# Attention block on eight cores: v computed with tokens on partitions for two head pairs at a time, and GpSimd waiting for the attention rows' low parts in the last pair

## The chip, the cores and the metric

One Trainium2 chip. The kernel runs on 8 cores, each with one image of the batch; the cores don't exchange anything. The time is device microseconds of the slowest core. Engines: PE (TensorE, matmuls; PEld are its weight loads), DVE (VectorE), ACT (ScalarE), POOL (GpSimd), SP (SyncE, which issues all DMAs here).

## The reference

For one image: 1024 tokens, 768 channels, 12 heads of 64 channels. Group normalisation over 32 groups, q, k and v, rotary embedding of q and k, softmax attention, output projection, residual.

```python
g = _gn(x)                                   # 32 groups, no scale
qkv = jnp.einsum('bnc,cd->bnd', g.reshape(B, N, C), qkv_w) + qkv_b
q, k, v = qkv.reshape(B, N, 3, nh, hd).transpose(2, 0, 3, 1, 4)
q, k = _apply_rope_cat(q, rope), _apply_rope_cat(k, rope)
attn = jax.nn.softmax(jnp.einsum('bhqd,bhkd->bhqk', q * SCALE, k), axis=-1)
out = jnp.einsum('bhqk,bhkd->bhqd', attn, v).transpose(0, 2, 1, 3).reshape(B, H, W, C)
y = x + jnp.einsum('bhwc,cd->bhwd', out, proj_w) + proj_b
```

## The kernel before

Every operand of a matmul is kept as a high part (fp32r) and a low part (what is left), and a product takes three matmuls: high by high, high by low, low by high. Heads go in six pairs of two, so that a pair fills 128 partitions. For one pair, q, k and v are each 18 matmuls (6 channel tiles by 3 kinds) for each half of 512 tokens: weights of 128 columns are stationary, 512 tokens move (`product`, L987 to L996, helper `project`). So the result stands with channels on partitions. q and k stay so. v is needed with tokens on partitions, as weights of the value matmuls: ACT copies the sums with the bias into raw_v (`evacuate`, L625), PE transposes raw_v in 8 blocks per head (`transpose_v`, L1039 and L1041), ACT copies the high part into vs (`v_hi`, L643), and DVE takes the low part (`v_lo`, L818). All these jobs, and the output products later, share one PSUM bank, bx, one after another in the order X_ORDER; a job waits on x_free until the one before is out of the bank.

A pair's attention is 32 tiles: two heads, two halves of queries, eight key blocks of 128; eight tiles are a unit. In tile i, PE makes the scores of tile i + 2 (`scores`, L1058, L1059), row maxima products ("max" jobs into by, L1101, read by DVE, L825), matmuls that turn four columns of negated maxima into a row ("row" jobs, L1107), the X jobs that the plan names for that tile, and the values of tile i (`values`, L1071 and L1077). ACT takes the exponential twice (L611 high, L612 full), DVE the low part (L804), GpSimd adds the high parts up for the softmax sum (`add_up`, L523, L528, the fold L536) and takes the low part of the sum (L541). DVE joins the results of a unit (L837, L839), and GpSimd scales them with the reciprocals (L552).

The order on PE is written out by hand: X_PLAN says which products of the next pair (and which transposes) are made in which tile; pair 0 has a plan of its own, the last pair only a transpose. q of pair 1 is made ahead of pair 0, beside the first maxima. Weights come through one buffer, w_raw: SP loads (`load_w`), ACT makes w_hi (L591), DVE w_lo (L793), in the tiles of SPLIT_W. w_hi and w_lo have two places: q and v share place 0, k has place 1. Rotary embedding: SP copies rotated rows into rot, GpSimd multiplies (L508, L509), DVE adds (L810) and takes low parts (L814).

In the last pair, ACT and GpSimd also split the output weights wp (L760, L571, tiles 0, 2 and 8), and ACT and DVE split the finished attention rows of pairs 0 to 3 in tiles 1, 3, 4 and 6 (`split_att` L681, `att_low` L856). From tile 6 on PE makes output products of those pairs (`out_part`, L1014), which DVE adds to the residual (L864). After the last tile, products of the last two pairs follow: `tail_early` with pair 4, `tail_late` with pair 5. The low part of the last rows' first half is GpSimd's (L584), that of the second half DVE's (L856).

Each engine works through its own queue in order; semaphores join them.

## Time and profile before

| | us |
|---|---|
| median of 3 runs (529.68 to 530.87) | 529.73 |
| the profiled execution | 531.23 |
| its span on the slowest core, first to last instruction | 529.5 |
| spans of the eight cores | 525.3 to 529.5 |
| busy in the span: PE / DVE / POOL / ACT | 477.8 / 420.1 / 360.4 / 348.7 |
| start, until PE's first product | 22.9 |
| values of pair 0 begin | 69.2 |
| values of the last pair begin | 416.4 |
| last values of the last pair | 508.8 |

Busy time counts instructions as the profiler records them. Matmuls overlap: one of 512 columns is recorded as about 0.39 us. A pair lasts from its first value matmul (L1071) to that of the next. The profile is one execution on the slowest core.

### The profile page before, as it was taken

Reading aid. Unit: us, or ns where it says so; the run is one execution under the profiler, and the core shown is the slowest. Engines: PE = TensorE matmul, PEld = TensorE weight load, DVE = VectorE, ACT = ScalarE, POOL = GpSimd, SP = SyncE. Lnnn points to the kernel's source line nnn. Section 1 sums busy time; section 2 is a strip of 40 time slices with the busy share of each in tenths; the row PEclk is TensorE's granted clock in tenths of the full one; section 3 lists DMA queues with packets and bytes.
Section 4 is the critical chain, followed back from the end, with each engine's and each line's share of the span. In section 5 each row is a group of like instructions: output and inputs, shape, how many; then the busy total and the mean of one; then the engine's idle time right before and its main releaser. Section 6 shows DMA issues by size and latency. Waiting matters only on the chain.

```text
span 529.5 us, 7023 instructions; the slowest of 8 cores (525.3 to 529.5 us)
## 1 busy us (share of the span) xinstructions
PE 477.8 (90%) x2086; PEld 371.6 (70%) x2086; DVE 420.1 (79%) x625; ACT 348.7 (66%) x606; POOL 360.4 (68%) x271
## 2 busy tenths in 40 slices
PE   0399999989999999999899999999999728999997
PEld 0288578666887777887778877788777416877785
DVE  5666579988788988779888898878898798575665
ACT  0442368878778687877788697777877928454630
POOL 5100039997769998698998599986989964535620
PEclk9999999999999999999999999999999958999999
DMA  8626721330622335214324235062145632200006
GB/s 208 199 59 141 177 71 30 81 81 21 151 70 71 87 74 121 79 40 121 71 61 110 71 89 121 21 150 70 42 107 172 132 127 107 72 4 1 20 12 238
DMA packets 24229, 48.72 MB, mean 92 GB/s; under 512 B 9344, under 2 KB 9344, under 8 KB 24192
## 3 DMA queue, kind: packets, MB, share of 16 engines
q1 hardware_dynamic: 24192, 48.28, 35.3%
q8 instruction: 17, 0.28, 0.2%
q14 instruction: 20, 0.16, 0.1%
HBM read 19.80 MB, written 3.19 MB: 43 GB/s over the span
## 4 chain that ended last, share of the span: by engine, by line
PE 66%; DVE 12%; issue 9%; ACT 8%; DMA 3%; POOL 1%; SPq 1%; ACTq 0%; DVEq 0%; POOLq 0%
PE bx L996 16%; PE by L1101 7%; PE bx L1014 7%; PE u L1077 6%; PE st L1058 6%; PE st L1059 6%; PE u L1071 6%; PE st L996 4%; DVE maxes L825 3%; DMA att<-xT 2%; ACT st L612 2%; DVE p_lo L804 2%; DVE raw_k L810 2%; PE by L1107 2%; PE st L1014 2%
## 5 line engine op out<-in xcount | busy, mean ns | idle before, releaser
L611 ACT ACTIVATE p_hi<-st 128x512 fp32r<-128x512 f32 x192 | 114.9, 598 | 86.7 <-PE st L1059 84.5
L804 DVE TENSOR_TENSOR p_lo<-st,p_hi 128x512 fp32r<-128x512 f32 x192 | 130.7, 683 | 22.6 <-ACT st L612 21.8
L528 POOL TENSOR_TENSOR acc<-acc,p_hi 128x512 f32<-128x512 f32 x92 | 126.5, 1396 | 27.8 <-ACT p_hi L611 23.1
L825 DVE TENSOR_REDUCE maxes<-by 128x1 f32<-128x512 f32 x192 | 124.7, 683 | 25.3 <-PE by L1101 25.2
L612 ACT ACTIVATE st<-st 128x512 f32<-128x512 f32 x192 | 114.5, 596 | 0.0
L523 POOL TENSOR_TENSOR acc<-p_hi 128x512 f32<-128x512 f32 x46 | 62.9, 1386 | 49.3 <-ACT p_hi L611 49.3
L1077 PE MATMUL u<-p_lo,vs 128*128 128x512 f32 x192 | 77.9, 406 | 5.2 <-DVE p_lo L804 3.7
L1071 PE MATMUL u<-p_hi,vs 128*128 128x512 f32 x192 | 77.7, 405 | 1.5 <-issue 1.5
L1058 PE MATMUL st<-qa,ka 128*128 128x512 f32 x192 | 76.2, 397 | 2.6 <-ACT qb L649 2.6
L1101 PE MATMUL by<-ka,qa 128*128 128x512 f32 x184 | 65.2, 408 | 13.6 <-DVE maxes L825 13.1
L1059 PE MATMUL st<-qb,kb 128*128 128x512 f32 x192 | 75.7, 394 | 0.0
L996 PE MATMUL bx<-xn_hi,w_hi 128*128 128x512 f32 x174 | 68.5, 394 | 0.2 <-DVE w_lo L793 0.2
L996 PE MATMUL bx<-xn_lo,w_hi 128*128 128x512 f32 x174 | 68.3, 392 | 0.0
L996 PE MATMUL bx<-xn_hi,w_lo 128*128 128x512 f32 x174 | 68.2, 392 | 0.0
L1101 PEld LDWEIGHTS by<-ka,qa 128*128 128x128 f32 x184 | 35.0, 190 | 28.5 <-DVE maxes L825 20.8
L1077 PEld LDWEIGHTS u<-p_lo,vs 128*128 128x128 f32 x192 | 36.7, 191 | 18.4 <-DVE p_lo L804 7.6
L541 POOL TENSOR_TENSOR sum_lo<-acc_sum,sum_hi 128x512 fp32r<-128x512 f32 x23 | 31.1, 1351 | 22.1 <-ACT sum_hi L677 21.8
L1058 PEld LDWEIGHTS st<-qa,ka 128*128 128x128 f32 x192 | 36.4, 190 | 11.8 <-issue 4.7
L1071 PEld LDWEIGHTS u<-p_hi,vs 128*128 128x128 f32 x192 | 36.6, 191 | 9.6 <-issue 3.2
L1059 PEld LDWEIGHTS st<-qb,kb 128*128 128x128 f32 x192 | 36.4, 189 | 8.0
L996 PEld LDWEIGHTS bx<-xn_hi,w_hi 128*128 128x128 f32 x174 | 32.7, 188 | 8.6 <-ACT raw_k L625 0.7
L996 PEld LDWEIGHTS bx<-xn_hi,w_lo 128*128 128x128 f32 x174 | 32.7, 188 | 7.1
(211 smaller groups left out, 802.8 us busy)
## 6 DMA issues: line engine op xcount, KB each, us to landing
w_raw<-wqkv SPq DMA_DIRECT2D x16, 384.0 KB, 3.7
ka<-k_hi SPq DMA_DIRECT2D x24, 256.0 KB, 4.3
att<-xT SPq DMA_DIRECT2D x6, 512.0 KB, 9.4
...
```

What stands on the lines that cost most here:

```text
L523: m = g.tensor_tensor(acc[:, j], p_hi[:, j], p_hi[:, 2 + j], ALU.add)
L528: m = g.tensor_tensor(acc[:, j], acc[:, j], p_hi[:, 2 * r + j], ALU.add)
L611: a.activation(p_hi[:, k], st[:, n % ST], ACT.Exp, scale=SCALE).then_inc(hi_done, 1)
L612: a.activation(st[:, n % ST], st[:, n % ST], ACT.Exp, scale=SCALE).then_inc(exp_done, 1)
L804: v.tensor_tensor(p_lo[:, n % (KT // 2)], st[:, n % ST], p_hi[:, i % KT], ALU.subtract).then_inc(lo_done, 1)
L825: v.tensor_reduce(maxes[:, i // 2, i % 2:i % 2 + 1], by[:, bank], AX.X, ALU.max, negate=True).then_inc(y_free[bank], 1)
L996: return t_.matmul(bank, wt[:, t * P:t * P + P], xt[:, t * N + half * Q:t * N + half * Q + Q], start=i == 0, stop=i == PROD - 1)
L1058: t_.matmul(st[:, n % ST], ka[h][:, key], qa[h][:, qs], start=True, stop=False)
L1059: t_.matmul(st[:, n % ST], kb[h][:, key], qb[h][:, qs], start=False, stop=True).then_inc(st_done, 1)
L1071: t_.matmul(u1[:], vs[h][:, k, 0:2 * D], p_hi[:, k], start=k == 0, stop=k == KT - 1)
L1077: t_.matmul(u2[:], vs[h][:, k, D:3 * D], p_lo[:, n % (KT // 2)], start=k == 0, stop=k == KT - 1).then_inc(pv_done, 1)
L1101: m = t_.matmul(by[:, bank], queries[:, qt * P:qt * P + P], keys[:, kh * Q:kh * Q + Q], start=True, stop=True)
```

## The change

v is no longer made with channels on partitions and transposed. xn is the stationary operand, 128 tokens at a time, and the weights of two pairs (four heads, 256 columns) move: `v_product`. For two pairs there are four jobs of 36 matmuls, each for two token blocks, and each job fills bx; `v_hi` and `v_lo` take it straight into vs, which now has five slots for heads. v's bias is left out there and is added to the attention rows when these are split (`split_att`, `att_low`). v of pairs 0 and 1 is made ahead of pair 0, in place of v of pair 0 and q of pair 1.

Pairs come in two kinds. Pairs 0, 2 and 4 (light) make q and k of the next pair and q of the one after, where there is one; pairs 1 and 3 (heavy) make k of the next pair and v of the next two. raw_q has two buffers. Weights of v use places 0 and 1, those of q and k. SPLIT_W and the orders of loads, rotations and splits on SP, ACT and DVE follow.

In the last pair GpSimd waits, ahead of its additions in tiles 1, 3, 5 and 7, for DVE to have finished the low parts of attention rows 0, 1, 2 and 3. The low part of the last rows' first half goes from GpSimd to DVE. The fold writes into acc itself.

```diff
-X_PLAN = {
-    0: [("q", 0, 11)], 1: [("q", 0, 2)], 2: [("q", 0, 2)], 3: [("q", 0, 3)], 4: [("tr", 0, 1)],
-    6: [("q", 1, 5)], 7: [("q", 1, 2)], 8: [("q", 1, 11)], 9: [("k", 0, 2)], 10: [("k", 0, 9)],
-    11: [("k", 0, 4)], 12: [("k", 0, 3)], 13: [("k", 1, 3)], 14: [("k", 1, 7)], 16: [("k", 1, 8)],
-    17: [("v", 0, 2)], 20: [("v", 0, 9)], 21: [("v", 0, 7)], 24: [("v", 1, 13)], 25: [("v", 1, 2)],
-    26: [("v", 1, 3)], 29: [("tr", 1, 0)],
+LIGHT_X_PLAN = {
+    0: [("q", 1, 0, 11)], 1: [("q", 1, 0, 2)], 2: [("q", 1, 0, 2)], 3: [("q", 1, 0, 3)],
+    5: [("q", 1, 1, 3)], 6: [("q", 1, 1, 5)], 7: [("q", 1, 1, 2)], 8: [("q", 1, 1, 8)], 9: [("k", 1, 0, 2)],
+    10: [("k", 1, 0, 9)], 11: [("k", 1, 0, 4)], 12: [("k", 1, 0, 3)], 13: [("k", 1, 1, 3)], 14: [("k", 1, 1, 7)],
+    16: [("k", 1, 1, 8)], 17: [("q", 2, 0, 2)], 20: [("q", 2, 0, 9)], 21: [("q", 2, 0, 7)], 22: [("q", 2, 1, 2)],
+    24: [("q", 2, 1, 11)], 25: [("q", 2, 1, 2)], 26: [("q", 2, 1, 3)],
 }
-FIRST_X_PLAN = {
-    0: [("k", 0, 9)], 1: [("k", 0, 3)], 2: [("k", 0, 1)], 3: [("k", 0, 5)], 4: [("tr", 0, 1)], 6: [("k", 1, 6)],
-    8: [("k", 1, 12)], 9: [("v", 0, 2)], 10: [("v", 0, 2)], 12: [("v", 0, 4)], 13: [("v", 0, 2)],
-    16: [("v", 0, 8)], 18: [("v", 1, 1)], 19: [("v", 1, 4)], 20: [("v", 1, 1)], 21: [("v", 1, 3)],
-    22: [("v", 1, 3)], 24: [("v", 1, 6)], 29: [("tr", 1, 0)],
+HEAVY_X_PLAN = {
+    0: [("k", 1, 0, 11)], 1: [("k", 1, 0, 2)], 2: [("k", 1, 0, 2)], 3: [("k", 1, 0, 3)], 4: [("k", 1, 1, 5)],
+    5: [("k", 1, 1, 3)], 6: [("k", 1, 1, 3)], 7: [("k", 1, 1, 2)], 8: [("k", 1, 1, 5)],
+    10: [("v", 1, 0, 14)], 11: [("v", 1, 0, 6)], 12: [("v", 1, 0, 4)], 13: [("v", 1, 0, 5)], 14: [("v", 1, 0, 7)],
+    16: [("v", 1, 1, 16)], 17: [("v", 1, 1, 5)], 18: [("v", 1, 1, 10)], 19: [("v", 1, 1, 5)],
+    21: [("v", 1, 2, 13)], 22: [("v", 1, 2, 10)], 23: [("v", 1, 2, 5)], 24: [("v", 1, 2, 8)],
+    26: [("v", 1, 3, 7)], 27: [("v", 1, 3, 7)], 28: [("v", 1, 3, 7)], 29: [("v", 1, 3, 5)], 30: [("v", 1, 3, 10)],
 }
-LAST_X_PLAN = {0: [("tr", 0, 1)]}
+def is_heavy(pair):
+    return pair % 2 == 1 and pair < LAST
 def x_plan(pair):
-    return LAST_X_PLAN if pair == LAST else X_PLAN if pair else FIRST_X_PLAN
-def transposes(pair):
-    return {i: (pair + j[1], j[2]) for i, jobs in x_plan(pair).items() for j in jobs if j[0] == "tr"}
+    plan = {} if pair == LAST else HEAVY_X_PLAN if is_heavy(pair) else LIGHT_X_PLAN
+    left = {i: [j for j in jobs if pair + j[1] < PAIRS] for i, jobs in plan.items()}
+    return {i: jobs for i, jobs in left.items() if jobs}
...
+SPLIT_W = {
+    0: {10: ("q", 2), 19: ("k", 2), 28: ("v", 2)}, 1: {9: ("v", 3), 31: ("q", 3)},
+    2: {4: ("k", 3), 10: ("q", 4), 19: ("k", 4), 28: ("v", 4)}, 3: {9: ("v", 5), 31: ("q", 5)}, 4: {4: ("k", 5)}, 5: {},
+}
+LIGHT_ROPE = {7: [("q", 0)], 8: [("q", 1)], 14: [("k", 0), ("k", 1)]}
+HEAVY_ROPE = {5: [("q", 0)], 8: [("q", 1)], 14: [("k", 0), ("k", 1)]}
+LIGHT_ROPE_ADD = {10: [("q", 0)], 11: [("q", 1)], 19: [("k", 0), ("k", 1)]}
+HEAVY_ROPE_ADD = {8: [("q", 0)], 11: [("q", 1)], 19: [("k", 0), ("k", 1)]}
...
+GIVE_WAY = {1: 1, 3: 2, 5: 3, 7: 4}
...
+def w_buf(o, e):
+    return {"q": 0, "k": 1, "v": e % 2}[o]
+def last_use(o, e):
+    return (o, e - e % 2, 3) if o == "v" else (o, e, 1)
+def w_before(o, e):
+    return max((j for j in W_ORDER[:W_AT[o, e]] if w_buf(*j) == w_buf(o, e) and j not in (("v", 0), ("v", 1))),
+               key=lambda j: W_AT[j])
+V_JOBS, V_HEADS, V_SLOTS = 4, 4, 5
+def v_base(e):
+    return 1 if e // 2 == 1 else 0
+def v_slot(e, h):
+    if e == 1:
+        return 1 - h
+    return v_base(e) + 2 * (e % 2) + h if e > 1 else 2 + h
...
+        acc_sum = acc[:, 0]
...
-                if nxt:
-                    if p:
-                        load_w("k", e)
-                    load_w("v", e)
-                else:
...
+                elif is_heavy(p):
+                    load_w("v", p + 2)
+                elif p:
+                    load_w("k", e)
...
+                elif not is_heavy(p):
+                    rotate(e, "q", 0)
+                    if p + 2 < PAIRS:
+                        load_w("q", p + 2)
+                    rotate(e, "q", 1)
...
+                    if not is_heavy(p) and p + 2 < PAIRS:
+                        load_w("k", p + 2)
                     rotate(e, "k", 0)
                 sums_to_columns(p * UNITS)
                 if nxt:
                     rotate(e, "k", 1)
+                    if is_heavy(p):
+                        load_w("q", p + 2)
                     sp.wait_ge(st_done, p * TILES + TILES // 2)
                     spread(e, 0, "q")
-                if nxt:
                     spread(e, 0, "k")
+                    if not is_heavy(p) and p + 2 < PAIRS:
+                        load_w("v", p + 2)
...
+                if not is_heavy(p) and p + 2 < PAIRS:
+                    for half in range(HALVES):
+                        rotate(p + 2, "q", half)
...
                 for i in range(TILES):
                     if i % KT == 1 and p * UNITS + i // KT:
                         split_sum(p * UNITS + i // KT - 1)
+                    if p == LAST and i in GIVE_WAY:
+                        pool.wait_ge(attlo_done, 2 * GIVE_WAY[i])
                     if i % 2 and i + 1 < TILES and p * UNITS + (i + 1) // KT < LAST_UNIT:
                         add_up(p, i + 1)
                     if p == LAST:
...
-            pool.wait_ge(atthi_done, 2 * LAST + 1)
-            g.tensor_tensor(att_lo(LAST, 0), att[:, LAST, 0:Q], att_hi(LAST, 0), ALU.subtract).then_inc(lastlo_done, 1)
...
+            def split_next(o, e):
+                act.wait_ge(w_load, 16 + 16 * (W_AT[o, e] - START_W))
+                free = w_before(o, e)
+                if free[1] == 0:
+                    act.wait_ge(first_done, "qk".index(free[0]) + 1)
                 else:
-                    act.wait_ge(x_done, X_AT[free] + 1)
-                split_w(o, e, w_raw[:], w_hi[:, W_BUF[o] * C:W_BUF[o] * C + C])
+                    act.wait_ge(x_done, X_AT[last_use(*free)] + 1)
+                split_w(o, e, w_raw[:], w_both(o, e, 0))
...
-            def v_hi(e, h):
-                act.wait_ge(x_done, X_AT["tr", e, h] + 1)
+                a.copy(hi[o][:], raw(o, e)[:]).then_inc(qkhi_done[o], 1)
+            def v_hi(e, j):
                 if e:
-                    act.wait_ge(pv_done, (e - 1) * TILES + (h + 1) * TILES // 2)
-                a.copy(vs[h][:, :, D:2 * D], bx[:].rearrange("p (t d) -> p t d", d=D)).then_inc(vhi_done, 1)
+                    act.wait_ge(x_done, X_AT["v", e, j] + 1)
+                    act.wait_ge(pv_done, (e - 1) * TILES + KT + 2 * j + 2)
+                else:
+                    act.wait_ge(first_v_done, j + 1)
+                bank = bx[:] if e else first_v_banks[j]
+                a.copy(v_part(e, j, 0), bank.rearrange("p (t s d) -> p t s d", t=2, s=V_HEADS)).then_inc(vhi_done, 1)
...
-                    a.copy(att_hi(t, half), att[:, t, half * Q:half * Q + Q]).then_inc(atthi_done, 1)
+                    a.activation(att_hi(t, half), att[:, t, half * Q:half * Q + Q], ACT.Identity,
+                                 bias=bias[:, t, 2:3]).then_inc(atthi_done, 1)
...
+            def v_lo(e, j):
+                dve.wait_ge(vhi_done, e // 2 * V_JOBS + j + 1)
+                bank, free = (bx[:], x_free) if e else (first_v_banks[j], first_v_free)
+                v.tensor_tensor(v_part(e, j, 1), bank.rearrange("p (t s d) -> p t s d", t=2, s=V_HEADS),
+                                v_part(e, j, 0), ALU.subtract).then_inc(free, 1)
...
-                    v.tensor_tensor(att_lo(t, half), att[:, t, half * Q:half * Q + Q], att_hi(t, half),
-                                    ALU.subtract).then_inc(attlo_done, 1)
+                    v.scalar_tensor_tensor(att_lo(t, half), att[:, t, half * Q:half * Q + Q], bias[:, t, 2:3],
+                                           att_hi(t, half), ALU.add, ALU.subtract).then_inc(attlo_done, 1)
...
-            att_low(LAST, [1])
+            att_low(LAST)
...
+            def v_product(e, i, j, bank):
+                token, n = 2 * j + i // PROD, i % PROD
+                t, kind = divmod(n, 3)
+                xt, low = ((xn_hi, 0), (xn_hi, 1), (xn_lo, 0))[kind]
+                at = i // PROD * V_HEADS * D
+                return t_.matmul(bank[:, at:at + V_HEADS * D], xt[:, t * N + token * P:t * N + token * P + P],
+                                 w_pairs(e, low)[:, :, t * P:t * P + P], start=n == 0, stop=n == PROD - 1)
...
+                        pe.wait_ge(x_free, X_AT[o, e, part])
+                        pe.wait_ge(wlo_done, W_AT[o, e + (o == "v")] + 1)
+                    m = v_product(e, i, part, bx[:]) if o == "v" else product(o, e, i, part, bx[:])
+                    if i == (2 * PROD if o == "v" else PROD) - 1:
...
-            def transpose_v(e, h):
-                pe.wait_ge(x_free, X_AT["tr", e, h])
-                if e == 0:
-                    pe.wait_ge(first_free, 3 * HALVES)
-                else:
-                    pe.wait_ge(x_free, X_AT["v", e, 1] + 1)
-                part = slice(h * D, h * D + D)
-                t_.matmul(bx[:, 0:D], raw["v"][part, 0:P], ident[part, part], start=True, stop=True)
-                for t in range(1, KT):
-                    m = t_.transpose(bx[:, t * D:t * D + D], raw["v"][part, t * P:t * P + P], ident[part, part])
-                m.then_inc(x_done, 1)
...
+            pe.wait_ge(wlo_done, W_AT["v", 1] + 1)
+            for j in range(V_JOBS):
+                if j >= 2:
+                    pe.wait_ge(first_free, j - 1)
+                for i in range(2 * PROD):
+                    if j == V_JOBS - 1 and i % 8 == 4:
+                        for job in Y_ORDER[i // 8 * 2:i // 8 * 2 + 2]:
+                            y_job(job)
+                    m = v_product(0, i, j, first_v_banks[j])
+                m.then_inc(first_v_done, 1)
             y_job(Y_ORDER[8])
-            pe.wait_ge(ahead_free, HALVES)
+            pe.wait_ge(first_free, 2 * HALVES)
+            pe.wait_ge(first_v_free, V_JOBS)
...
-                pe.wait_ge(*((lastlo_done, 1), (attlo_done, 2 * LAST + 1))[half])
+                pe.wait_ge(attlo_done, 2 * LAST + half + 1)
```

The two heads of pair 1 stand in swapped slots of vs, and the host swaps the columns of that pair's v weights to match.

## Rows read from the trace of the kernel before

**Rows 1.** Windows by pair: from:to, length, busy PE PEld DVE ACT POOL, clock, DMA share, GB/s.

```profile
69.23:135.49 66.26, 62.73 (x275) 47.02 (x274) 57.02 (x88) 51.64 (x92) 55.65 (x41) 1.00 0.24 59
135.49:206.38 70.89, 69.42 (x311) 54.11 (x310) 60.17 (x92) 55.24 (x97) 60.10 (x44) 1.00 0.35 84
...
347.30:416.41 69.11, 67.21 (x309) 52.84 (x308) 57.46 (x90) 53.61 (x95) 60.08 (x45) 1.00 0.39 101
416.41:449.57 33.16, 18.89 (x66) 13.36 (x67) 31.01 (x34) 21.35 (x38) 21.69 (x15) 0.78 0.44 132
```

**Rows 2.** Timeline, two successive products: start us, us, engine, line, operation, out<-in, count.

```profile
67.63 0.39 PE L996 MATMUL bx<-xn_hi,w_lo 128*128 128x512 f32 x1
...
67.86 0.39 PE L996 MATMUL bx<-xn_hi,w_hi 128*128 128x512 f32 x1
```

**Rows 3.** Page part 5 (busy us, mean ns; idle before), subtraction of p; timeline, wp.

```profile
L804 DVE TENSOR_TENSOR p_lo<-st,p_hi 128x512 fp32r<-128x512 f32 x192 | 130.7, 683 | 22.6 <-ACT st L612 21.8
...
418.79 1.83 POOL L571 TENSOR_TENSOR xn_lo<-w_raw,xn_hi 128x768 fp32r<-128x768 f32 x1
```

**Rows 4.** Timeline, first unit of the last pair; last line from pair 2.

```profile
422.05 10.56 DVE L856 TENSOR_TENSOR w_hi<-att,xn_hi 128x512 fp32r<-128x512 f32 x1
...
422.38 1.27 POOL L541 TENSOR_TENSOR sum_lo<-acc_sum,sum_hi 128x512 fp32r<-128x512 f32 x1
...
429.58 2.48 POOL L528 TENSOR_TENSOR acc<-acc,p_hi 128x512 f32<-128x512 f32 x2
...
433.87 1.39 PE L1101 MATMUL by<-ka,qa 128*128 128x512 f32 x2 [10.88 <-DVE maxes L825]
...
249.93 3.48 DVE L810 TENSOR_TENSOR raw_k<-raw_k,rot 128x512 f32<-128x512 f32 x2
```

**Rows 5.** Timeline, pair 0, tile 4: before and after one head's transposes.

```profile
76.16 0.39 PE L1059 MATMUL st<-qb,kb 128*128 128x512 f32 x1
...
77.28 0.52 PEld L1107 LDWEIGHTS by<-ident_r,neg_m 128*128 128x128 f32 x4
```

**Rows 6.** Timeline, pair 1, tiles 9 and 13; last line: line 793, min/median/max ns.

```profile
153.11 0.39 PE L1058 MATMUL st<-qa,ka 128*128 128x512 f32 x1
...
154.77 0.61 ACT L677 CAST sum_hi<-acc_sum 128x512 fp32r<-128x512 f32 x1
...
165.09 0.94 ACT L591 ACTIVATE w_hi<-w_raw,rstd 128x768 fp32r<-128x768 f32 x1
...
166.06 2.07 DVE L793 SCALAR_TENSOR_TENSOR w_lo<-w_raw,rstd,w_hi 128x768 fp32r<-128x768 f32 x1 [0.88 <-ACT w_hi L591]
...
L793 DVE SCALAR_TENSOR_TENSOR w_lo<-w_raw,rstd,w_hi x16: 1008/1512/2066, 22.8 to 377.8; 128x768 fp32r<-128x768 f32 x16
```

**Rows 7.** Timeline ahead of pair 0: maxima, their minimum, loads of the row matmuls.

```profile
59.66 2.57 DVE L825 TENSOR_REDUCE maxes<-by 128x1 f32<-128x512 f32 x4
...
62.26 0.16 DVE L832 TENSOR_REDUCE neg_m<-maxes 128x4 fp32r<-128x8 f32 x1
...
63.35 0.52 PEld L1107 LDWEIGHTS by<-ident_r,neg_m 128*128 128x128 f32 x4
```

**Rows 8.** Timeline and windows, the last pair's first unit and its end.

```profile
415.63 0.68 DVE L837 TENSOR_TENSOR t<-u,t 64x512 f32<-64x512 f32 x1
...
446.78 0.73 DVE L864 SCALAR_TENSOR_TENSOR sin<-bx,bias_p,sin 128x512 f32<-128x512 f32 x1
...
447.57 0.50 PE L1014 MATMUL bx<-xn_hi 128*128 128x512 f32 x1 [1.83 <-DVE sin L864]
...
445.00:450.00 5.00, 3.17 (x12) 2.15 (x11) 4.97 (x8) 3.61 (x6) 2.10 (x3) 0.85 0.70 277
450.00:455.00 5.00, 5.00 (x19) 3.95 (x18) 2.81 (x6) 2.05 (x4) 3.42 (x3) 0.81 0.44 144
```

**Rows 9.** Timeline of the end: the last scaling, the first late product.

```profile
514.02 0.87 DVE L974 TENSOR_TENSOR att<-acc_sum,acc 64x256 f32<-64x256 f32 x2
...
514.84 0.39 PE L1014 MATMUL bx<-qb,xn_hi 128*128 128x512 f32 x1
```

More of the change, by code:

```diff
@@ L725, in _ @@
             for p in range(PAIRS):
-                e, nxt, made, turned_v = p + 1, p < LAST, evacuations(p), transposes(p)
-                splits = SPLIT_W if p else FIRST_SPLIT_W
+                e, nxt, made, splits = p + 1, p < LAST, evacuations(p), SPLIT_W[p]
                 for i in range(TILES):
@@ L921, in _ @@
             for p in range(PAIRS):
-                e, nxt, turned_v = p + 1, p < LAST, transposes(p)
-                splits = SPLIT_W if p else FIRST_SPLIT_W
+                e, nxt, made, splits = p + 1, p < LAST, evacuations(p), SPLIT_W[p]
                 for i in range(TILES):
@@ L926, in _ @@
                         unit_sum(p * UNITS + i // KT - 1)
-                    if i in turned_v:
-                        v_lo(*turned_v[i])
+                    if i in made and made[i][0] == "v":
+                        v_lo(*made[i][1:])
                     for j in y_jobs_at(p, i):
```

273 lines of the change are left out of this document (120 added, 153 removed).

## The prediction

> **What bounds the kernel now.** I read the page's first part, then the busy time of each engine pair by pair, then waits, then the timeline wherever a wait was long. PE is the busiest engine (90% of the span). Pairs 1 to 4 take 70.89, 71.24, 69.68 and 69.11 us, mean 70.23, with PE busy for 97 to 98% of it; DVE has 10 us to spare, ACT 15 [rows 1]. So inside the pairs a microsecond of PE work counts. How much it counts is seen in pair 0, which makes 36 products fewer. Successive 512-column products start 0.23 us apart [rows 2], so 36 are 8.3 us, but pair 0 is only 4.0 us shorter (66.26, [rows 1]): about half is taken up by other waits. Close to full load the rate must be higher; I take three quarters as the **rate** at which PE time turns into span, ends one half and one.
>
> The last pair is different. Its first unit (eight key tiles) takes 33.16 us with PE busy for 18.89 [rows 1]. One DVE instruction there, the first low part of the attention rows, lasts 10.56 us, where such a subtraction takes 0.68 [rows 3]; it ends 0.55 us after GpSimd comes to rest at 432.06, and PE then had waited 10.88 us [rows 4]. I call this the hang.
>
> **The change, part by part.**
>
> 1. *Transposes gone.* At tile 4 the matmul before them starts at 76.16, the next could start at 76.39, and the row matmuls behind the transposes start at 77.28 [rows 5]: 0.89 us for one head. Eleven of the twelve groups lie in the pairs: 9.8 us of PE time, at the rate -7.3 (ends -4.9 and -9.8). ACT's two raw v copies per pair go too, worth nothing by themselves, because ACT is not the bound.
>
> 2. *v products of 256 columns.* 216 products of 512 become 432 of 256, each with its own weight load. No row shows this size. Lower end: half of 0.23, nothing extra. Upper end: four row matmuls of 128 columns have their loads within 0.52 us, 0.19 for the last, so 0.11 apart [rows 5]; a line from 0.11 at 128 columns to 0.23 at 512 gives 0.15 at 256, that is +0.07 us per old product. I take 0.123: the time above pure streaming at 512 columns (0.23 less 512 columns at 2.4 GHz, 0.016) is added to 256 columns at that clock. This is nearest to the 512-column row, the load being 128 columns in both. It costs +0.016 per old product: 144 of them in pairs 1 and 3 make +2.3, at the rate +1.7; 72 ahead of the pairs make +1.1 (in term 6). Upper ends: +10 and +5.
> The Trainium skill (Perfetto Trace Analysis, Identifying the Most-Contended Engine) judges TensorE's headroom by the busy share of weight loads; by that reading loads of 0.19 us could not follow closer than 0.19, and the change would cost some 33 us. The trace speaks against it: the four loads above lie 0.11 apart while each is recorded as 0.19 [rows 5].
>
> 3. *Work moved between pairs.* Pair 0 now makes 108 (old) products instead of 72, pair 4 makes 72 instead of 108, the rest keep 108; ahead of the pairs 144 stay 144. Pair 0 then costs about 4.0 more and pair 4 about 4.0 less [rows 1]: zero, ends -2 and +2.
>
> 4. *Weight splits just before use.* Buffers of v are now those of q and k. In pairs 1 and 3 the second v weights are split at tile 9, because k uses the buffer until tile 8, and v starts at tile 10; the next q is split at tile 31, because v uses its buffer until tile 30, and q starts at tile 0. Before, 3 to 4 tiles lay between. Count from the scores of such a tile: ACT starts rounding the sum 1.66 us later (153.11 to 154.77) and is free 0.6 after that; w_hi then takes until w_lo starts, 0.97 (165.09 to 166.06); w_lo lasts 1.01 at the least and 2.07 at the most, where GpSimd is in the way [rows 6]. That is 4.2 to 5.2 us. PE has 9 matmuls ahead of the product, 9 x 0.23 = 2.1. The gap is 2.1 to 3.1; the tile 31 case has no rounding but 8 matmuls, 1.8 against 3.7 to 4.7, much the same. Four gaps of 2.6 are 10.4, at the rate +7.8. Ends 0 (all taken up by existing slack) and +12.4. Queued behind PE's wait are the values and next scores, and so ACT and DVE.
> The loads and q rotations that SP issues earlier than before hide behind whole units of 16 us; their queue neighbours, the copies of sums to columns, wait for later work anyway. The one extra start load (384 KB) is covered, since rope's tables are not the last to be waited for there.
>
> 5. *The last pair.* GpSimd now waits at tiles 1, 3, 5 and 7 until DVE has made attention rows 0, 1, 2 and 3. Behind the wait stand its additions, wp's low parts and the fold; ACT's exponentials of the next unit wait for the additions, and PE's output products for wp's low parts. DVE's own work up to the first output part is 8 subtractions of p and 8 of attention rows, 0.68 each [rows 3], 10 maxima of 0.64 (four take 2.57, [rows 7]), the unit's sums 1.36 (two of 0.68, [rows 8]) and a minimum of 0.16 [rows 7]: 18.8 us. GpSimd's instructions are 2.48 for two additions [rows 4] and 1.83 for one part of wp [rows 3]. Walking both queues, DVE arrives four times while GpSimd is at work (wp and sum_lo until 423.65, then wp, then additions twice) and loses 2.4, 1.9, 1.7 and 1.6: 7.6. From 415.63 on, the output part then starts at 442.0, against 446.78 [rows 8]: -4.8. The products after it ran partly at the lower clock, after 1.83 us of PE idle in a half-busy stretch: the granted clock is 0.85 at 445 to 450 and 0.81 at 450 to 455 [rows 8], so for about 1.5 + 1.9 us it was at the lower of its two levels, 1.2 GHz, where a matmul takes up to twice as long; some 1.5 us are lost, which now come back. Together -6.3. Ends: -2, if the clock falls again in this half-busy unit; -11, if all of the hang's 9.9 excess and the clock come back.
> The fused form of the subtraction (with v's bias) costs nothing more: w_lo, fused too, takes 1.01 for 768 columns [rows 6], in proportion 0.68 for 512.
>
> 6. *Before the first scores.* The third v_lo (0.68, as the subtraction of p, which also reads PSUM and SBUF [rows 3]) stands between the maxima, so the minimum, at 62.26 now, comes 0.7 later; the row matmuls no longer wait for transposes until 63.35 [rows 7], 0.9 earlier. With the +1.1 of term 2, partly beside DVE's maxima: +0.5, ends -1 and +5.
>
> 7. *The end.* The first half's low part of the last rows goes from GpSimd to DVE, behind the last scaling, which ends at 514.89. It is ready at 514.89 + 0.69 = 515.58; PE wants it at 514.84 [rows 9]: +0.75, ends 0 and +1.3.
>
> Folding into acc itself adds no wait: sum_lo already stands ahead of the next additions in GpSimd's queue.
>
> **Sum.** -7.3 + 1.7 + 0 + 7.8 - 6.3 + 0.5 + 0.75 = -2.85. The profiled execution took 531.23 (span 529.5 and 1.7 around it), 1.5 above the median of the runs. So 528.4 for such an execution, and on the median 529.73 - 2.85 = **526.9**.
>
> **The rivals.**
> *A, the splits hide.* If PE arrives late at tiles 10 and 0 anyhow, term 4 is zero: 519.1. For it: PE waits for DVE's maxima now and then; against it: PE's 98% [rows 1]. 0.20.
> *B, the whole hang comes back.* Term 5 at -11: 522.2. 0.10.
> *C, 256 columns cost 0.15.* 0.054 more per old product: 72 x 0.054 = 3.9 ahead of the pairs and 144 x 0.054 x 0.75 = 5.8 in them: 536.6, slower. The row matmuls speak for it, the 512-column pitch against. 0.08.
> *D, slower by the clock.* The gaps of term 4 may bring the clock down, as 1.83 us of idle did at 447.57 [rows 8]. The low stretch there cost 1.5, so four cost 6.0: 532.9. It decides if a gap of 2 us suffices in a full stretch; against it, only a half-busy stretch shows it. 0.13.
> *E, the wait misses its cause, slower.* Elsewhere DVE waits for the rest of one GpSimd instruction only: two instructions of 0.68 take 3.48 together at 249.93 [rows 4]. A wait through eight would then have another cause than the shared access, GpSimd's rest would not cure it, and term 5 is zero: 533.2. Against it: the hang ends just as GpSimd rests [rows 4]. 0.09.
> The Trainium skill (SBUF — State Buffer, Who interferes with whom) says that the one that starts first keeps the shared ports for its whole instruction and the other is blocked until then; by that rule DVE would have had its turn at 422.4, and E would hold. The 10.56 us do not agree with it [rows 4].
>
> **How the numbers follow.** The forecast has 0.40, with its own range 521 to 532 (terms 4 and 5 at their nearer ends). Within 0.3%, about what a measurement of this kernel can tell from no change, means 528.1 to 531.3. Of the forecast 0.24 falls below, 0.12 inside, 0.04 above; A and B fall below, C, D and E mostly above (0.02 inside). Faster 0.54, same 0.14, slower 0.32. The range 516 to 534.5 leaves out C, the lower part of A and the upper part of D and E, about 0.2.
>
> **What would show it.** Right: no transposes; v products 0.12 to 0.13 apart; PE gaps of 2 to 3 us, released by DVE's w_lo, at tiles 10 of pairs 1 and 3 and tiles 0 of pairs 2 and 4; a first unit of the last pair of 26 to 28 us, with no attention low part above 3 us; a gap below 1 us in the output tail. Wrong: v products 0.15 or more apart (C), no such gaps (A), clock below 1 inside pairs 1 to 4 (D), a low part still near 10 us (E).

## The result and the profile after

The changed kernel takes 556.22 us (median of four runs, 555.61 to 557.12), the kernel before 529.73 in the same measurement: a ratio of 1.0494 (95% interval 1.0470 to 1.0519). Here and below, runs in which the cores of a die went at a lower clock throughout are left out of the medians. Forecast were 526.9 and a range up to 534.5. The change is slower by 26.5 us, and the prediction was wrong.

Windows by pair of the changed kernel, the counterpart of [rows 1] (from:to, length, busy PE PEld DVE ACT POOL, clock, DMA share, GB/s); the last line is the first unit of the last pair:

```profile
69.70:143.30 73.60, 69.11 (x291) 54.17 (x290) 59.69 (x85) 52.86 (x93) 55.65 (x41) 0.95 0.30 71
143.30:224.30 81.00, 72.57 (x366) 59.10 (x365) 59.46 (x95) 52.90 (x94) 59.05 (x45) 0.96 0.33 75
224.30:298.10 73.80, 68.55 (x293) 53.88 (x292) 60.65 (x88) 54.90 (x96) 59.48 (x44) 0.98 0.31 80
298.10:378.90 80.80, 72.38 (x365) 59.51 (x364) 59.13 (x95) 52.99 (x94) 58.93 (x45) 0.96 0.31 71
378.90:446.20 67.30, 59.87 (x246) 45.48 (x244) 53.95 (x84) 50.16 (x90) 56.33 (x42) 0.95 0.34 87
446.20:474.70 28.50, 19.41 (x66) 13.06 (x67) 28.16 (x33) 21.70 (x37) 23.48 (x17) 0.92 0.57 164
```

Lengths from the first value matmul of one pair to that of the next give the whole account:

| us | pair 0 | 1 | 2 | 3 | 4 | last pair, first unit |
|---|---|---|---|---|---|---|
| before | 66.26 | 70.89 | 71.24 | 69.68 | 69.11 | 33.2 |
| after | 73.66 | 80.96 | 73.84 | 80.82 | 67.32 | 28.4 |
| difference | +7.4 | +10.1 | +2.6 | +11.1 | -1.8 | -4.7 |

With +0.4 ahead of the pairs and +0.8 behind that unit this is +25.9, the difference of the spans of the two profiled cores (555.4 and 529.5). So the loss sits in pairs 0 to 3, the heavy ones (1 and 3) above all. PE, busy for 98% of pair 1 before, now is for 90%, and the granted clock, 1.00 in every pair before, is below 1 in every pair. Pairs 0 to 3 together are 31.2 longer. PE's gaps above 0.3 us in them grow from 6.6 to 24.2, that is 17.6; outside these gaps 10.7 of full clock are missing (none before); 2.9 are left for PE's own work.

What PE waited for, from the waits view (out, line, releaser: us in total, times, longest us). In the kernel before PE waited 0.2 us in all for w_lo, 0.7 for neg_m and not once for raw_q from ACT:

```profile
PE bx L1049 <- ACT raw_q L681: 7.2, 2, 3.8
PE bx L1058 <- DVE w_lo L844: 4.4, 2, 2.2
PE bx L1049 <- DVE w_lo L844: 3.6, 2, 1.8
PE by L1155 <- DVE neg_m L883: 6.4, 6, 2.0
```

*The hand-off gaps.* Timeline of tile 10 in pair 1 (start us, us, engine, line, operation, idle before it): w_lo ends at 165.02, and PE has stood since 162.98; its weight load starts again at 165.13.

```profile
162.61 0.94 ACT L652 ACTIVATE w_hi<-w_raw,rstd 128x768 fp32r<-128x768 f32 x1
163.58 1.44 DVE L844 SCALAR_TENSOR_TENSOR w_lo<-w_raw,rstd,w_hi 128x768 fp32r<-128x768 f32 x1
165.16 0.36 PE L1058 MATMUL bx<-w_hi,xn_hi 128*128 128x256 f32 x1 [2.18 <-DVE w_lo L844]
```

This gap, 2.15 us, was forecast at 2.1 to 3.1. Windows of one microsecond show what came behind it (columns as above):

```profile
163.00:164.00 1.00, 0.00 (x0) 0.00 (x0) 1.00 (x3) 1.00 (x3) 1.00 (x1) 1.00 0.00 0
165.00:166.00 1.00, 0.84 (x7) 0.87 (x8) 1.00 (x3) 0.00 (x0) 1.00 (x1) 1.00 0.00 0
166.00:167.00 1.00, 1.00 (x7) 1.00 (x7) 0.22 (x1) 0.00 (x0) 1.00 (x2) 0.60 0.00 0
168.00:169.00 1.00, 1.00 (x4) 0.81 (x3) 0.00 (x0) 0.00 (x0) 0.00 (x0) 0.50 0.00 0
169.00:170.00 1.00, 1.00 (x5) 0.76 (x5) 0.20 (x1) 0.61 (x2) 0.00 (x0) 0.69 0.00 0
170.00:171.00 1.00, 1.00 (x8) 0.92 (x8) 1.00 (x2) 0.48 (x1) 0.93 (x1) 1.00 0.00 0
```

The granted clock goes to 0.50, the lower of the two levels (1.2 GHz), while PE is full. From 166 to 170 it is 0.60, 0.50, 0.50 and 0.69: 0.40 + 0.50 + 0.50 + 0.31 = 1.7 us of full clock are missing. The gap at tile 0 of pair 2 (218.28 to 220.06) is followed by another 1.7. With two smaller waits for maxima (0.84 and 0.65) and one of 1.92 ahead of the row matmuls of tile 20, idle PE in pair 1 is 2.15 + 0.84 + 1.92 + 0.65 + 1.78 = 7.3 us. Add 3.4 of clock: 10.7, for a pair that is 10.1 longer and whose PE work is somewhat less. The wait at tile 20, which the prediction had not seen, is this row:

```profile
191.47 0.63 PE L1155 MATMUL by<-ident_r,neg_m 128*128 128x128 f32 x4 [1.96 <-DVE neg_m L883]
```

The old plan had nine products of v at tile 20, between the last maxima and the rows; the heavy plan has none.

*The stall of the light pairs.* Timeline of pair 0, tiles 19 to 23:

```profile
111.69 2.05 DVE L844 SCALAR_TENSOR_TENSOR w_lo<-w_raw,rstd,w_hi 128x768 fp32r<-128x768 f32 x1
113.67 3.47 DVE L860 TENSOR_TENSOR raw_k<-raw_k,rot 128x512 f32<-128x512 f32 x2
117.17 1.04 ACT L692 CAST k_hi<-raw_k 128x1024 fp32r<-128x1024 f32 x1 [3.88 <-DVE raw_k L860]
119.25 0.68 ACT L681 ACTIVATE raw_q<-bx,bias 128x512 f32<-128x512 f32 x1
119.98 0.80 PE L1049 MATMUL bx<-xn_hi,w_hi 128*128 128x512 f32 x1 [3.79 <-ACT raw_q L681]
```

The split of the next k's weights stands at tile 19, in front of k's rope additions. ACT, whose queue holds the rounding of k ahead of the evacuation of q, waits 3.88 us for them, and PE 3.79 us for the bank. At 120 to 125 the granted clock is 0.50.

### The profile page after: what moved, and what is told of

Read it like the earlier page. It is cut to its first block, busy times and chain, and to the rows that moved or that the text cites. A ratio compares the mean times of both kernels' runs of the same rounds, so it can differ in the third digit from the quotient of the medians.

```text
span 555.4 us, 7213 instructions; the slowest of 8 cores (550.7 to 555.4 us)
## 1 busy us (share of the span) xinstructions
PE 484.6 (87%) x2194; PEld 385.0 (69%) x2194; DVE 418.9 (75%) x625; ACT 342.4 (62%) x594; POOL 351.9 (63%) x270
## 4 chain that ended last, share of the span: by engine, by line
PE 64%; DVE 15%; ACT 8%; issue 7%; DMA 3%; POOL 2%; SPq 1%; ACTq 0%; DVEq 0%; POOLq 0%
PE bx L1049 13%; PE bx L1076 6%; PE st L1106 6%; PE u L1125 6%; PE u L1119 6%; PE st L1107 6%; PE by L1149 6%; PE bx L1058 5%; DVE maxes L876 5%; PE st L1049 3%; DVE p_lo L853 2%; ACT st L672 2%; DMA att<-xT 2%; PE by L1155 2%; PE u L1058 2%
## 5 line engine op out<-in xcount | busy, mean ns | idle before, releaser
L589 POOL TENSOR_TENSOR acc<-acc,p_hi 128x512 f32<-128x512 f32 x92 | 122.2, 1349 | 34.5 <-ACT p_hi L671 29.5
L1119 PE MATMUL u<-p_hi,vs 128*128 128x512 f32 x192 | 79.5, 414 | 3.0 <-DVE t L888 3.0
L1106 PE MATMUL st<-qa,ka 128*128 128x512 f32 x192 | 78.4, 408 | 2.6 <-ACT qb L709 1.7
L1107 PE MATMUL st<-qb,kb 128*128 128x512 f32 x192 | 78.1, 407 | 0.0
L1049 PE MATMUL bx<-xn_hi,w_hi 128*128 128x512 f32 x126 | 51.4, 408 | 10.8 <-ACT raw_q L681 7.2
L602 POOL TENSOR_TENSOR sum_lo<-acc,sum_hi 128x512 fp32r<-128x512 f32 x23 | 31.3, 1360 | 41.9 <-ACT sum_hi L737 41.8
L1049 PE MATMUL bx<-xn_lo,w_hi 128*128 128x512 f32 x126 | 50.5, 401 | 0.0
L1049 PE MATMUL bx<-xn_hi,w_lo 128*128 128x512 f32 x126 | 50.0, 397 | 0.0
L1049 PEld LDWEIGHTS bx<-xn_hi,w_hi 128*128 128x128 f32 x126 | 24.3, 193 | 18.7 <-ACT raw_q L681 8.1
L613 POOL TENSOR_TENSOR att<-att,recip_b 64x512 f32<-64x512 f32 x23 | 29.8, 1313 | 8.9 <-DMA recip_b<-reciprocals 8.6
## 6 DMA issues: line engine op xcount, KB each, us to landing
att<-xT SPq DMA_DIRECT2D x6, 512.0 KB, 10.5
```

The lines of the kernel that those rows point to most:

```text
L589: m = g.tensor_tensor(acc[:, j], acc[:, j], p_hi[:, 2 * r + j], ALU.add)
L1049: return t_.matmul(bank, wt[:, t * P:t * P + P], xt[:, t * N + half * Q:t * N + half * Q + Q], start=i == 0, stop=i == PROD - 1)
L1106: t_.matmul(st[:, n % ST], ka[h][:, key], qa[h][:, qs], start=True, stop=False)
L1107: t_.matmul(st[:, n % ST], kb[h][:, key], qb[h][:, qs], start=False, stop=True).then_inc(st_done, 1)
L1119: t_.matmul(u1[:], vs[:, v_slot(p, h), k, 0:2 * D], p_hi[:, k], start=k == 0, stop=k == KT - 1)
```

## Experiments

**Each suspected cause by itself.** Four versions of the changed kernel. The first fills the four gaps with work that nobody uses:

```diff
                         pe.wait_ge(x_free, X_AT[o, e, part])
+                        if (o, e, part) in (("v", 2, 0), ("v", 4, 0), ("q", 3, 0), ("q", 5, 0)):
+                            for _ in range(9):
+                                t_.matmul(bx[:], xn_hi[:, 0:P], xn_hi[:, 0:Q], start=True, stop=True)
                         pe.wait_ge(wlo_done, W_AT[o, e + (o == "v")] + 1)
```

> The changed kernel, with nine more 512-column products (about 9 x 0.228 = 2.05 us, their result is written over) on PE in each of the four gaps in front of the first product that waits for its weights' low part (tile 10 of pairs 1 and 3, tile 0 of pairs 2 and 4). Theory: the idle stretch is what brings PE's granted clock down, and each gap costs its own 2 us and then about 3.4 us at 0.5, that is 1.7 us more. Then the gaps stay as long as they are but are busy, the low stretches behind them are gone, and the time falls by 4 x 1.7 = 7 us, to about 549. Rival: the clock falls for another reason (the load of the pair, whatever PE does in the gap): low stretches and time stay, 556 within 1.5 us. Second rival: the low stretch lies beside slack and costs nothing: clock back at 1.0, time at 556.

Measured: 552.1, 4.1 less, for 7 expected. The low stretches behind the filled gaps are gone, and the missing clock of pairs 0 to 3 falls from 11.8 to 8.4, but in each heavy pair one came behind the 1.92 us wait at tile 20 (here 184.88 to 186.80):

```profile
185.00:186.00 1.00, 0.00 (x0) 0.00 (x0) 1.00 (x3) 1.00 (x2) 1.00 (x1) 1.00 0.00 0
187.00:188.00 1.00, 1.00 (x6) 0.90 (x6) 1.00 (x2) 0.38 (x1) 1.00 (x2) 0.60 0.00 0
188.00:189.00 1.00, 1.00 (x4) 0.81 (x3) 1.00 (x2) 0.20 (x1) 1.00 (x1) 0.50 0.00 0
```

So the idle stretch is what precedes the lower clock, and the clock has a price of its own: 3.4 us of it came back with 4.1 us of time. When the gap in front is filled, the lower clock can come behind the next idle stretch.

Next, the light pairs' split behind the rope additions:

```diff
-    0: {10: ("q", 2), 19: ("k", 2), 28: ("v", 2)}, ...
-    2: {4: ("k", 3), 10: ("q", 4), 19: ("k", 4), 28: ("v", 4)}, ...
+    0: {10: ("q", 2), 22: ("k", 2), 28: ("v", 2)}, ...
+    2: {4: ("k", 3), 10: ("q", 4), 22: ("k", 4), 28: ("v", 4)}, ...
```

> The changed kernel with the second k weights of pairs 0 and 2 split at tile 22 in place of 19; they are needed only at the next pair's tile 0. Theory: in the third unit of these pairs DVE's w_lo at tile 19 stands in front of the two k rope additions, so ACT's rounding of k at tile 20 starts late and holds back the evacuation of the q half made ahead, and PE waits 3.8 us for the bank, then runs some 5 us at the lower clock. With the split behind the additions the third units of pairs 0 and 2 go from 23.6 and 22.3 to about 18, and the time falls by 9 to 10 us, to about 546.5. Rival: the bank is wanted too early whatever DVE does, because the second half of the q made ahead starts at tile 22, one tile after the first half ends: PE still waits 2 us or more there, and the time falls by less than 3 us.

Measured: 548.7, 7.5 less. The third units of pairs 0 and 2 fall to 18.0 and 18.4. The waits view has 1.9 us for this wait where the changed kernel had 7.2:

```profile
PE bx L1049 <- ACT raw_q L681: 1.9, 2, 1.0
```

The cause is shown; the gain is about four fifths of what was expected.

Then the heavy pairs' splits a tile earlier (tiles 8 and 30 for 9 and 31), alone and with the light ones':

> The changed kernel with the second v weights of pairs 1 and 3 split at tile 8 in place of 9 and the q weights behind them at tile 30 in place of 31, in each case right behind ACT's reading of the last product that used the buffer. Theory: each split is a tile (2 us) earlier, so the four gaps of about 2 us shrink to 0 to 0.5 us and the clock has no cause to fall behind them; at 2.0 + 1.7 each that is -15 us, about 541. Rival: w_lo is not late because of its place but waits for its raw weights or for work in front of it on ACT and DVE: the gaps stay above 1 us and the time falls by less than 5 us. Second rival: PE's next wait, for DVE's maxima, takes the place of these, -8 us or less although the gaps are gone.

> Both moves of the splits together (tile 22 for k of pairs 0 and 2, tiles 8 and 30 for v and q of pairs 1 and 3). Theory: the two causes are independent, so the gains add: -9.7 - 15, about 531, level with the kernel before. By the prediction's other terms with every split hidden it would be 520 (530.3 - 7.3 + 1.7 - 6.3 + 0.5 + 0.85). If it stays near 531, about 10 us are lost to something that neither names: the saved transposes do not shorten the pairs, or other waits are left inside them.

Measured: 553.4 and 547.9, that is 2.8 and 8.3 less. At tile 0 the gaps are hardly shorter (1.5 to 1.6 us for 1.8), as the first rival had it. At tile 10 they are gone, and there the second rival was right: w_lo, 1.53 us of DVE's queue at tile 8, now stands ahead of the maxima of tile 9, and PE waits for those (both moves together, pair 1):

```profile
156.82 1.53 DVE L844 SCALAR_TENSOR_TENSOR w_lo<-w_raw,rstd,w_hi 128x768 fp32r<-128x768 f32 x1 [0.55 <-ACT w_hi L652]
159.61 0.50 PE L1149 MATMUL by<-ka,qa 128*128 128x512 f32 x1 [2.14 <-DVE maxes L876]
```

Moving the split moved the wait; PE has no products at tile 9 to cover it.

**Covering the gaps.** In place of an earlier split, products that need only the high part go first:

```diff
+            def high_first(i):
+                return divmod(i, 2) if i < 2 * CT else (i - 2 * CT, 2)
...
-                t, kind = divmod(i, 3)
+                t, kind = high_first(i) if e else divmod(i, 3)
...
-                        pe.wait_ge(wlo_done, W_AT[o, e + (o == "v")] + 1)
+                        pe.wait_ge(whi_done, W_AT[o, e + (o == "v")] + 1)
+                    if i == 2 * CT:
+                        pe.wait_ge(wlo_done, W_AT[o, e + (o == "v")] + 1)
```

> The changed kernel with the products of q, k and v ordered so that the 12 that need only the weights' high part come first and the 6 with the low part last; the wait for w_lo stands in front of the thirteenth (v: thirteenth of the first bank), that for w_hi in front of the first. Theory: the four gaps are a chain ACT's w_hi, then DVE's w_lo, with nothing for PE to do; w_lo (1.0 to 2.1 us and its place in DVE's queue) is then covered by 12 x 0.12 = 1.4 us of v products or 12 x 0.23 = 2.7 of q products, so no gap above 1 us is left there. In the run with filled gaps the low clock then came behind the next gap, the 1.9 us in front of the row matmuls at tile 20 of pairs 1 and 3, so I expect that here too: 4 x 1.8 of gaps and two of the four low stretches saved, about 10 us, near 546. Rival: whatever is taken from these gaps comes back as a wait for DVE's maxima, as it did when the splits were a tile earlier: 552 or more.

> The changed kernel with four mends: high parts first; k's weights of pairs 0 and 2 split at tile 22; the second half of the q made ahead starts at tile 24 in place of 22; in pairs 1 and 3 the second bank of v ends at tile 18 and the third starts at tile 20, so that products lie in front of the row matmuls there. Theory: what the changed kernel lost in its pairs is idle PE (7.3 us in pair 1: 2.15 + 0.84 + 1.92 + 0.65 + 1.78) and the lower clock behind it (two stretches of about 1.7), while its PE work is not more than before (69 us in a heavy pair). With the gaps covered, heavy pairs take 70.5 and light ones 69 to 70, so the whole takes about 525 to 528, faster than the kernel before. Rival: waits move to DVE's maxima and p's low parts, because a pair with v's products at half the length gives PE less to do beside DVE's work: 535 or more.

High parts first: 547.5, 8.7 less. The four gaps are 0.7 us each, and in pair 1 a low stretch again follows the wait at tile 20; the missing clock of pairs 0 to 3 falls from 11.8 to 5.1. All four mends: 537.9, a ratio of 1.0133 (1.0116 to 1.0150). Windows by pair of this kernel:

```profile
69.60:140.20 70.60, 67.89 (x292) 52.31 (x291) 58.30 (x85) 52.88 (x93) 56.41 (x41) 1.00 0.31 74
140.20:214.50 74.30, 69.05 (x365) 56.73 (x364) 58.17 (x93) 52.82 (x94) 59.59 (x45) 1.00 0.33 75
214.50:285.70 71.20, 67.63 (x293) 52.78 (x292) 60.60 (x91) 54.96 (x96) 59.27 (x43) 1.00 0.36 90
285.70:360.60 74.90, 69.41 (x366) 56.80 (x365) 58.02 (x93) 52.81 (x94) 61.80 (x47) 1.00 0.32 75
```

The clock is 1.00 in pairs 0 to 3 (the longest gap there is 1.63 us). 18.3 of the 26.5 us are back, so the waits and the clock were the larger part of the loss. But the time is the rival's (535 or more), not the 525 to 528 of the theory. PE is busy for 69.05 and 69.41 in pairs 1 and 3, where it was for 69.42 and 68.53 before, but these pairs are 3.5 and 5.2 longer than they were, because five waits of 0.6 to 1.6 us are left in each (for the units' sums, for maxima, for w_hi; none for p's low parts, which the rival had also named). None was tried further.

**The same gaps by hand, in the kernel before.** v's split moves from tile 13 to tile 17, where its products begin:

```diff
-SPLIT_W = {5: "k", 13: "v", 28: "q"}
+SPLIT_W = {5: "k", 17: "v", 28: "q"}
```

> The kernel before with v's weights of pairs 1 to 4 split at tile 17, where their first products stand, in place of tile 13: four gaps made by hand, of 2.5 to 3.5 us each by the count of the prediction's term 4, in a kernel whose pairs show no clock below 1. Theory: idle PE in an otherwise full stretch costs itself and then a stretch at 0.5 of about 3.4 us, 1.7 us more: 4 x (3.0 + 1.7) = 19, about 549. The prediction's term 4: idle alone, three quarters of it lost: 4 x 3.0 x 0.75 = 9, about 539. Rival: the bank or DVE's maxima would have held PE anyway, below 534.

> The kernel before with v's weights split at tile 17 (554.5 us by itself, four gaps of 3.2 to 3.4 us), and 14 more 512-column products (3.2 us, written over) on PE in each gap. Theory: the lower clock behind the gaps is about 1.7 to 3 us each: no granted clock below 1 in the loop before the last pair, and about 10 us back, 544 to 547; what is left is the idle time itself and later waits. Rival: the later waits for p's low parts are the cost and the clock is beside them: the time stays above 552 though the clock is at 1.

Measured: 554.5 and 552.9. The gaps are 3.21, 3.23, 3.21 and 3.41, 13.1 us in all, and pairs 1 to 4 grow from 280.9 to 311.9: 2.4 us of span for each microsecond of these gaps, where the prediction had 0.75. (The first unit of the last pair fell to 26.5 in that run, of which below.) Filling the gaps gave back almost nothing: about 12 us later PE waits for p's low parts. That wait has another path behind it than the gap. SP loads the next weights into w_raw when w_lo is done (`load_w`), and the copies of k's rotated rows stand behind that load in SP's queue. With the split moved they come about 8 us later in the pair, GpSimd waits for them, DVE's additions of k wait for GpSimd, and p's low parts stand behind these in DVE's queue (pair 1 of the filled version, where w_lo ends at 173.96):

```profile
173.99 0.34 SPq L338 DMA_DIRECT2D w_raw<-wqkv  x1
178.76 1.30 POOL L508 TENSOR_TENSOR raw_k<-raw_k,cos 128x512 f32<-128x512 f32 x1 [9.68 <-DMA rot<-raw_k]
184.75 1.66 DVE L810 TENSOR_TENSOR raw_k<-raw_k,rot 128x512 f32<-128x512 f32 x1 [2.64 <-POOL rot L509]
186.33 0.68 DVE L804 TENSOR_TENSOR p_lo<-st,p_hi 128x512 fp32r<-128x512 f32 x1
```

The lower clock sets in during that wait or right behind it. These windows are of the filled version:

```profile
185.00:186.00 1.00, 0.00 (x0) 0.00 (x0) 1.00 (x1) 0.00 (x0) 1.00 (x2) 1.00 0.63 135
186.00:187.00 1.00, 0.00 (x0) 0.00 (x0) 1.00 (x2) 0.56 (x1) 1.00 (x1) 0.60 0.00 0
191.00:192.00 1.00, 1.00 (x4) 0.71 (x4) 0.75 (x2) 0.95 (x3) 1.00 (x1) 0.50 0.96 209
```

The rival expected for the filled version was right about the time, not about the clock, which did not stay at 1: the missing clock of pairs 1 to 4 is 15.4 without the filling and 13.7 with it, and the time differs by 1.6. So the 2.4 is no price of idle PE. Of the 31 us, the gaps are 13.1, PE's waits for p's low parts grow by 7.1 (from 3.0 to 10.1), and outside idle time 13.4 of full clock are missing; a few smaller waits became shorter.

**The last pair.** The waits of GpSimd alone in the kernel before, and the changed kernel without them:

```diff
+                    if p == LAST and i in GIVE_WAY:
+                        pool.wait_ge(attlo_done, 2 * GIVE_WAY[i])
```

> The kernel before with only the last part of the change: GpSimd waits at tiles 1, 3, 5 and 7 of the last pair for DVE's attention rows 0 to 3. By the prediction's term 5: -6.3 us, about 524; by the changed kernel's trace (first unit of the last pair 28.4 for 33.2): -4.8 and whatever clock comes back, 525.5. Rival: the gain needs something else of the change (the fused low parts of attention rows, the fold into the sum's own buffer): no change.

> The changed kernel without GpSimd's waits in the last pair. Theory: the long wait of DVE's first attention low part through GpSimd's instructions is back, the first unit of the last pair goes from 28.4 to about 33, and the time is 5 to 6 us longer, about 561. Rival: the fused low part of the changed kernel does not suffer the wait, the unit stays near 28 and the time at 556.

In the kernel before they save 5.3 us: 525.7, a ratio of 0.9903 (0.9883 to 0.9924). On the slowest core the low part that took 10.56 takes 0.77:

```profile
421.80 0.77 DVE L860 TENSOR_TENSOR w_hi<-att,xn_hi 128x512 fp32r<-128x512 f32 x1
```

This version beats both kernels. But the changed kernel without them is faster too, 554.6 for 556.2 (ratios of 1.0445 and 1.0494), and the first unit of its last pair takes 27.3 for 28.4. Its rows:

```profile
448.77 3.53 DVE L907 SCALAR_TENSOR_TENSOR w_hi<-att,bias,xn_hi 128x512 fp32r<-128x512 f32 x1 [0.22 <-ACT xn_hi L741]
450.50 1.26 POOL L602 TENSOR_TENSOR sum_lo<-acc,sum_hi 128x512 fp32r<-128x512 f32 x1
451.90 3.20 POOL L584 TENSOR_TENSOR acc<-p_hi 128x512 f32<-128x512 f32 x2
```

I first took the three-operand form of these instructions for the cure and tried it both ways:

```diff
-                    v.tensor_tensor(att_lo(t, half), att[:, t, half * Q:half * Q + Q], att_hi(t, half),
-                                    ALU.subtract).then_inc(attlo_done, 1)
+                    v.scalar_tensor_tensor(att_lo(t, half), att[:, t, half * Q:half * Q + Q], 0.0, att_hi(t, half),
+                                           ALU.add, ALU.subtract).then_inc(attlo_done, 1)
```

> The kernel before with one edit: the attention rows' low parts are made by the three-operand form that the change also uses (here with 0.0 as the added scalar) in place of a plain subtraction of two tensors; no waits on GpSimd. Theory: the change's form, not its waits, ends the long wait, because in the changed kernel without the waits those instructions took 1.5 to 3.5 us beside a busy GpSimd and none was held for 10 us, while the plain form was held for 10.56 us in the kernel before. Then the first unit of the last pair falls from 33.2 to about 27.5 and the time by 5 to 6 us, to about 525. Rival: the long wait comes from the phase of the two engines' instructions, which the change shifts: unit and time stay as before, 530 to 531.

> The changed kernel without GpSimd's waits and with the attention rows' low parts made by the plain subtraction of two tensors, as in the kernel before (v's bias is then left out of the low parts, so the output is not the reference's). Theory of the form: DVE's first attention low part is again held for about 10 us while GpSimd works, the first unit of the last pair goes from 27.3 to about 33, and the time from 554.6 to about 560. Rival (phase of the two queues): no instruction above 4 us, 554 to 555.

> The kernel before with both: the three-operand form and GpSimd's waits. If both cure the same wait, the second adds nothing: 525 to 526, or about 1.5 us above the form alone, because in the changed kernel the waits cost 1.6. Rival: each cures a part, and together they give 8 us or more: 522 or less.

That theory fell: 530.0 (ratio 0.9998), 553.5 and 525.0. The new form hangs in the kernel before, the old one does not in the changed kernel (first row: the kernel before with the new form; then the changed kernel with the old one, and GpSimd beside it):

```profile
421.21 10.58 DVE L856 SCALAR_TENSOR_TENSOR w_hi<-att,xn_hi 128x512 fp32r<-128x512 f32 x1
```

```profile
447.64 2.94 DVE L907 TENSOR_TENSOR w_hi<-att,xn_hi 128x512 fp32r<-128x512 f32 x1 [0.21 <-ACT xn_hi L741]
449.99 1.71 POOL L602 TENSOR_TENSOR sum_lo<-acc,sum_hi 128x512 fp32r<-128x512 f32 x1
```

By the traces of the kernel before, it goes by when DVE's instruction starts beside GpSimd's queue. The eight cores of one execution differ in this by up to two tenths of a microsecond, so their traces vary it; the slowest core of the kernel before is in [rows 4]. The table has the first low part on every core, and by how much it starts ahead of GpSimd's next instruction, which follows the one at work without a break:

| kernel | cores | starts ahead by, us | lasts, us |
|---|---|---|---|
| before | all 8 | 0.31 to 0.33 | 10.54 to 10.56 |
| before, new form | 0, 2, 4, 6, 7 | 0.24 to 0.31 | 10.47 to 10.58 |
| the same execution | 1, 3, 5 | 0.16 to 0.18 | 0.75 to 0.81 |
| before, with the waits | 0, 1, 3, 5, 6, 7 | 0.26 to 0.33 | 2.09 to 2.16 |
| the same execution | 2, 4 | 0.14 to 0.18 | 0.76 to 0.77 |
| before, v's split at tile 17 | all 8 | 0.14 to 0.17 | 0.74 to 0.76 |

In these rows DVE gets in between two instructions of GpSimd at 0.14 to 0.18; at 0.24 to 0.33 it stands until GpSimd's queue pauses. In the execution with the new form the five cores with the hang have spans of 525.7 to 528.5, the three without it 518.7 to 522.2. So the waits work as forecast in the kernel before: on six cores the low part ends in the pause that they make. On the other two, the slowest among them, there was nothing to end. In the changed kernel DVE starts at another moment, and no core has the hang, with or without the waits (2.84 to 3.56 us). Without the waits DVE gets in there at a break of 0.14 us between sum_lo (to 451.76) and the additions (from 451.90), or, as in the last rows, between two instructions without a break. Why one start wins its turn and another loses it stays open.

**The transposes by themselves**, in the kernel before with GpSimd's waits; six of eight are left out:

```diff
-                for t in range(1, KT):
+                for t in range(1, 2):
```

> The kernel before with GpSimd's waits of the last pair (525.7 us by itself), and of each group of eight transposes of v only the first two are made, so v is wrong and the output is not the reference's. By the prediction's term 1: 0.89 us a group, six of eight left out, three quarters of it turned into span: 11 x 0.89 x 0.75 x 0.75 = -5.5 us, about 520. Rival: the transposes' time is taken up by other waits (the row matmuls right behind them wait for DVE's minimum anyway): -2 us or less, 524 or more.

Measured: 521.3, a ratio of 0.9844 (0.9818 to 0.9871) against 0.9903 with the waits alone. The difference, 0.0059 x 530 = 3.1 us (1.3 to 4.9 by both intervals), is what 11 x 0.89 x 0.75 = 7.3 us of PE time were worth: a rate of 0.42. All eight would give 4.2 by this estimate (1.7 to 6.5).

## Why the prediction was wrong

- *Term 4, the splits, failed, and with it the forecast.* Place, releaser and length of the gaps were right: 4.4 + 3.6 = 8.0 us of idle PE for 10.4 forecast. The step that failed is "at the rate": work taken from PE and idle time put on PE were priced alike, +7.8 in all. Idle time came back at more than its length, because the granted clock fell behind three of the four gaps (1.7 us apiece). High parts first cut the four gaps from 8.0 to 2.8 and saved 8.7.
- *Rival D named the clock.* Its price per low stretch, 1.5, was measured as 1.7; its chance was 0.13 for 0.40 of the forecast. But its 532.9 is 23 short as well: it counted four stretches where pairs 0 to 3 had six (two in each heavy pair, one at the stall of each light pair, that of pair 0 twice as long), because it did not see the stalls and the wait at tile 20.
- *"Ends 0" for what was moved.* The prediction costed the new places of the splits for PE's first product only. In the light pairs the k split moved ahead of the rope additions on DVE and so held ACT's queue: 7.5 us. The rule that every queue a step is moved past counts was applied to SP and not to DVE.
- *Terms 2 and 3 held for the products, not for their cover.* Successive products of v start 0.12 apart, as forecast (0.123); C is out:

```profile
199.48 0.28 PE L1058 MATMUL bx<-w_lo,xn_hi 128*128 128x256 f32 x1
199.60 0.28 PE L1058 MATMUL bx<-w_hi,xn_lo 128*128 128x256 f32 x1
```

  Pair 0 with the mends is 4.3 longer, for +4.0 forecast; pair 4 gained 1.8, for 4.0. What the count of PE time missed is that the plan of the heavy pairs leaves tiles 9 and 20 empty, where products had covered DVE's maxima; the price of that by itself was not measured.
- *Term 1 was probably too large*: 4.2 in place of 7.3, a rate of 0.42 for 0.75. The near end, 4.9, lies inside the interval of the estimate.
- *Term 5 is two findings.* In the kernel before the waits save 5.3, forecast 6.3, so E is out there. In the changed kernel the first unit is 4.7 shorter, the first part of the term almost to the tenth, but that is luck: without the waits it is 27.3, that is 5.9 shorter, and they cost 1.6 there. The second part, 1.5 of clock in the products after it, did not come back: the second unit takes 23.06 for 23.18, at a clock of 0.95 both times.
- *Terms 6 and 7 held*: +0.4 for +0.5, and +0.9 for +0.75, with a gap of 0.73 in the tail. A fell, the splits do not hide; B did not happen.
- *Not all of the miss is term 4's.* With its gaps at the 2.8 us that high parts first leaves, the forecast would be 521; the kernel with all four mends takes 537.9. Of these 17 us, by estimate from the rows above, term 1 accounts for about 3, term 5 for 1.6, and the waits for maxima and units' sums in pairs 1 and 3 for about 6 by their length. The cause of the rest stays open.

The Trainium skill (SBUF — State Buffer, Who interferes with whom) says that the port pair shared by DVE and GpSimd is an exclusive lock, and that a DVE instruction with two inputs in SBUF contends for it with a GpSimd instruction that reads SBUF. The rows agree as to the block: in the changed kernel without the waits sum_lo takes its 1.26 us while DVE stands. But the one that waits need not be the next to get the lock: DVE stood through a whole series of instructions, 10.58 us, and not through one.
